# Classes and ranks ahead of a read and a scan, and a second quarter's normalisation ahead of norms and a last addition, in a fused scan, attention and experts kernel

## The chip, the cores and the metric

The kernel runs on one core of one Trainium2 chip. Its engines are TensorE (PE), VectorE (DVE), ScalarE (ACT), GpSimd (POOL) and SyncE (SP), which issues most transfers. The metric is the device time of one execution in microseconds, lower is better, as the median of several runs.

## The reference, cut to what matters

The input is x, 32 sequences of 750 steps and 64 channels. Three state space layers are followed by a linear attention with a quadratic feature map and by a mixture of 16 experts, of which each token uses two. Between the layers the length is halved by pair means.

```python
def _ssm_layer(x, A_log, Dp, W_dbc, W_dt, b_dt):
    A = -jnp.exp(A_log)
    dbc = jnp.einsum('ble,ce->blc', x, W_dbc)
    delta, Bm, Cm = jnp.split(dbc, [DT_RANK, DT_RANK + N_STATE], axis=-1)
    delta = jax.nn.softplus(jnp.einsum('blr,er->ble', delta, W_dt) + b_dt)
    dA = jnp.exp(delta[..., None] * A)
    dBx = (delta * x)[..., None] * Bm[:, :, None, :]
    ...
    y = jnp.einsum('blen,bln->ble', hs, Cm)
    return y + Dp * x
h = _L0_tok_ref(x, ...)
h = h + _L0_attn_ref(_layernorm(h, axis=-1), ...)
h = h + _L0_ffn_ref(_layernorm(h, axis=-1), ...)
```

In the attention, q and k are divided by their norms per head (8 heads of 8), and the products of pairs of their elements are features. The feed-forward is `silu(x w1) * (x w2)` per expert, projected by w3 and weighted by the gate.

## The kernel before

**Tiling.** 128 partitions hold two groups of 64 channels. The state space part is cut into 8 phases (layer and columns) of 4 or 2 units each, 28 units of about 750 columns (numbers 0 to 27). `LAST` is 26, the first unit of the last phase (phase 7, units 26 and 27, the third layer). Every engine runs the same loop, `for n in range(-2, UNITS): period(n)`, then `attention()` and `experts()`, each with its own instructions in the order in which the code is written. No scheduler moves them. Engines wait for each other through counting semaphores (`wait_ge`).

**States.** Of the 64 states of a channel, those whose decay underflows for every time step ("fast") are not scanned: their part is one quadratic product. Two slow ones are scanned. Which are fast depends on the data and is found per phase by a chain across the engines: extremes of the projected step width, then `bounds` and `exponents` on ScalarE, a transpose on PE (`bounds_transposed`), `classes` on VectorE (a maximum, L1477, and two comparisons, L1479 and L1480, which give `fast` and `slow`), `ranks` on PE (L639, L640) and `fast_weights` on ScalarE (L1110), `quadratic` on PE (L645), `ranked_and_quadratic` on VectorE (rank L1484, count L1485, masked matrix L1486), `onehot_of` on ScalarE (L1115, L1117), `picks` on PE (L652) and `picks` on VectorE (L1490), and `spread_weights` on ScalarE. For the last phase all of this from `bounds` on stands in period 25 (in the code `brief(n) == 1`, k == 1).

**A unit on VectorE.** `load(n, j)` (L1517) scales the input of state j in PSUM, `recur(n, j)` (L1524) scans it, `read(n, j)` (L1536) multiplies by the output weights, `product` (L1496), `by_delta` (L1502) and `output` (L1509) make the quadratic part. On ScalarE, `magnitudes` (L1051), `rectified` (L1057), `tails` (L1063), `tails_logarithms` (L1067) and `softplus(n, 2)` make the step width, `decay` (L1091) the decay of a state. PE runs `mixed` (the quadratic part, L534 and L535), `summed` and `weighted_b`.

**The seam to the attention.** The attention takes the 3008 columns of the result in eight steps r of 376 (the change in a few words calls the second of them, r = 1, the second quarter). Its first steps are already done in periods 26 and 27: `first_center` (PE, L792), `first_squares` (ScalarE, L1260), `first_variance` (PE, L804), `first_deviation` (ScalarE, a logarithm L1265 and an exponential L1267), `first_normalized` (VectorE, L1716), `project_qkv` (PE, L825) and `qkv_bias` (VectorE, L1731), four each for a quarter, through two PSUM banks, so that the third projection waits for the first bias. Then come the norms of q and k: `qk_squares` (ScalarE, L1284), `qk_sums` (VectorE, L1741 and L1743), `qk_norms` (ScalarE, L1288 and L1290), `qk_scale` (VectorE, L1750, then k L1751 and q L1752), `k_linear` and `q_linear` (ScalarE, L1296 and L1302). Period 27 does them for quarter 0, and centre, variance, deviation and normalisation for quarter 1. `last_add` (VectorE, L1544) adds the last state of unit 27 into the result.

**Behind period 27** each engine runs `more_slots(7)`: it reads `count` into a register and branches, and only if there are more than two slow states does it loop. On VectorE:

```python
m = v.value_load(count[0:1, p:p + 1], min_val=0, max_val=NS)   # L1550
with v.If(m > STATIC):                                         # L1551
    ...
with v.Else():
    v.sem_inc(more_v, 3 * MORE * U)                            # L1567
```

Then `attention()` begins. PE waits for `last_add` and GpSimd's `more_slots`, then projects quarter 1 (which waits for `first_normalized(1)`) and forms moments(0), for which GpSimd makes the products of k (L2022, released by the scaling of k, L1751) and ScalarE the linear part. VectorE adds the four biases of quarter 1, makes the products of q (L2022 too), and multiplies moments(0) by its weights (L1762). `norm_step` puts a wait for its own operation behind each step of `qk_scale`; the instruction that comes next carries that wait.

## Time and profile before

| | before |
|---|---|
| median of 3 runs | 737.26 us (736.69 to 741.12) |
| profiled execution | 737.14 us, of which span 735.3 us |
| mean granted TensorE clock | 0.952 |
| busy, share of the span | PE 93%, DVE 72%, ACT 59%, POOL 60% |
| chain that ended last, share of the span | PE 44%, DVE 6%, ACT 3%, issue 1%, DMA 1% |
| periods -2 to 27 | up to about 333 us |
| attention | up to about 476 us |
| experts | from there to the end |

Times in the rows are microseconds from the first instruction of the span. "Busy" of PE comes from modelled ends of pipelined matmuls, so a busy PE is not one at its peak. The granted clock of TensorE (PEclk) is 1.0 at 2.4 GHz and 0.5 at 1.2 GHz. In a timeline the bracket behind a row is the idle time of the engine before it and the instruction that ended it; engines whose name ends in q are sequencers, whose register, branch and semaphore instructions don't count as busy. The chain that ended last is followed back from the last instruction, step by step, to what released it.

### The profile page before, as it was taken

To read this page: it belongs to the slowest core of one execution; us is meant where nothing else is said; L and a number is where in the kernel's file an instruction comes from. 1 tells how busy PE (TensorE), PEld (TensorE's weight loads), DVE (VectorE), ACT (ScalarE), POOL (GpSimd) and SP (SyncE) were. 2 spreads that over 40 slices of the span, in tenths; PEclk is the share of its full clock that TensorE was granted. 3 is DMA by queue.
4 is the path that set the end of the run, shared out by engine and by line. 5 is a ranking of instruction groups with operands and counts; after the bars stand their busy time and mean duration, and the time that the engine had idled before them with its cause. 6 is when DMAs were issued, how large, how long until landed. Compare 5 with 4: busy or idle time off the path is not lost.

```text
span 735.3 us, 12090 instructions
## 1 busy us (share of the span) xinstructions
PE 681.2 (93%) x3898; PEld 347.9 (47%) x3898; DVE 529.0 (72%) x837; ACT 432.9 (59%) x795; POOL 441.6 (60%) x410
## 2 busy tenths in 40 slices
PE   8799999999999997756998888899999999999997
PEld 6345454544545443424566655644343434344342
DVE  2479999999999999595468888467572736446371
ACT  4678787878788875633566665356261625345260
POOL 2568887878788876754666666266161735436250
PEclk8689999999999999785999999799999999999999
DMA  6345554435544443115000000099274452718000
GB/s 211 98 109 153 164 169 128 128 96 140 129 132 126 133 116 109 51 35 115 2 1 5 4 4 5 17 211 217 45 161 92 110 117 57 168 36 174 22 1 22
DMA packets 34319, 70.09 MB, mean 95 GB/s; under 512 B 5620, under 2 KB 21448, under 8 KB 33864
## 3 DMA queue, kind: packets, MB, share of 16 engines
q1 hardware_dynamic: 33656, 68.59, 37.6%
q8 instruction: 35, 0.57, 0.3%
q10 hardware_dynamic: 592, 0.63, 0.3%
q14 instruction: 36, 0.29, 0.2%
HBM read 66.77 MB, written 2.43 MB: 94 GB/s over the span
## 4 chain that ended last, share of the span: by engine, by line
PE 44%; DVE 6%; ACT 3%; issue 1%; DMA 1%; POOL 0%; SPq 0%; DVEq 0%; POOLq 0%; ACTq 0%
PE pair L911 22%; PE pair L997 11%; PE pair L825 3%; ACT big L1310 2%; PE pair L874 2%; PE pair L840 2%; PE pair L888 1%; DMA big<-dispatched 1%; PE pair L792 1%; PE pair L850 1%; PE pair L897 1%; PE pair L903 1%; DVE big L1690 1%; DVE big L1691 1%; DVE big L1702 0%
## 5 line engine op out<-in xcount | busy, mean ns | idle before, releaser
L1996 POOL TENSOR_TENSOR hidden<-xs,big 128x502 f32<-128x502 f32 (+1 forms) x96 | 111.7, 1165 | 135.3 <-PE pair L911 116.8
L1377 ACT ACTIVATE tmp<-pair 128x502 f32<-128x502 f32 (+1 forms) x192 | 102.4, 586 | 113.9 <-PE pair L911 113.9
L2022 POOL TENSOR_TENSOR big<-big 94x512 f32<-94x512 f32 (+3 forms) x120 | 89.0, 778 | 44.9 <-DVE big L1751 44.9
L1843 DVE TENSOR_TENSOR big<-pair,tmp 128x502 f32<-128x502 f32 (+1 forms) x144 | 91.2, 675 | 30.6 <-ACT tmp L1377 25.3
L911 PE MATMUL pair<-xs,w 64*128 64x502 f32 (+1 forms) x384 | 98.5, 588 | 0.0
L911 PE MATMUL pair<-hidden,w 64*128 64x502 f32 (+1 forms) x384 | 97.2, 581 | 1.0 <-POOL hidden L1996 0.9
L1524 DVE TENSOR_TENSOR_SCAN pair<-tmp,pair 128x750 f32<-128x750 f32 (+1 forms) x56 | 95.8, 1710 | 1.1 <-ACT tmp L1091 0.7
L1868 POOL TENSOR_TENSOR big<-big,work 128x750 f32<-128x750 f32 (+1 forms) x28 | 45.7, 1633 | 63.9 <-ACT big L1067 63.9
L534 PE MATMUL pair<-big,work 128*128 128x512 f32 x112 | 62.7, 642 | 0.0
L997 PE MATMUL pair<-big,w 128*64 128x502 f32 (+1 forms) x288 | 61.5, 584 | 0.0
L911 PEld LDWEIGHTS pair<-hidden,w 64*128 64x128 f32 x384 | 37.6, 186 | 44.4 <-issue 42.0
L911 PEld LDWEIGHTS pair<-xs,w 64*128 64x128 f32 x384 | 36.4, 186 | 44.5 <-issue 39.6
L1517 DVE TENSOR_TENSOR pair<-pair,big 128x750 f32<-128x750 f32 (+1 forms) x56 | 51.9, 927 | 6.5 <-PE pair L535 6.5
L1836 DVE TENSOR_TENSOR resid<-resid,pair 128x502 f32<-128x502 f32 (+1 forms) x6 | 4.1, 677 | 65.0 <-PE pair L997 65.0
L1871 POOL TENSOR_TENSOR work<-work 128x750 f32<-128x750 f32 (+1 forms) x28 | 46.2, 1650 | 7.4 <-ACT work L1082 7.4
L1091 ACT ACTIVATE tmp<-big,picked 128x749 f32<-128x749 f32 (+2 forms) x56 | 49.2, 908 | 0.1
L1878 POOL TENSOR_TENSOR big<-big 128x750 f32<-128x750 f32 (+1 forms) x28 | 46.7, 1669 | 1.7 <-issue 0.9
L1873 POOL TENSOR_TENSOR big<-big,work 128x750 f32<-128x750 f32 (+1 forms) x28 | 46.0, 1644 | 2.2
L1843 DVE TENSOR_TENSOR hidden<-pair,tmp 128x502 f32<-128x502 f32 (+1 forms) x48 | 30.3, 674 | 14.1 <-PE pair L911 7.2
L997 PEld LDWEIGHTS pair<-big,w 128*64 128x64 f32 x288 | 20.7, 137 | 39.8 <-issue 39.8
L534 PE MATMUL pair<-big,quad 128*128 128x512 f32 x56 | 33.3, 678 | 5.9 <-DVE work L1509 5.3
L619 PE MATMUL pair<-tmp,packed 128*128 128x375 f32 (+1 forms) x96 | 35.7, 493 | 0.0
(202 smaller groups left out, 1316.7 us busy)
## 6 DMA issues: line engine op xcount, KB each, us to landing
spread<-rowsd SPq DMA_DIRECT2D x144, 187.5 KB, 3.8
big<-dispatched SPq DMA_DIRECT2D x40, 502.0 KB, 6.7
big<-in_x SPq DMA_DIRECT2D x12, 375.0 KB, 4.8
spread<-rowsd SPq DMA_DIRECT2D x24, 187.0 KB, 3.7
big<-dispatched SPq DMA_DIRECT2D x8, 498.0 KB, 6.4
w<-in_w SPq DMA_DIRECT2D x5, 512.0 KB, 6.7
big<-in_x SPq DMA_DIRECT2D x1, 1500.0 KB, 7.4
out<-resid SPq DMA_DIRECT2D x8, 187.0 KB, 7.2
```

What stands on the lines that cost most here:

```text
L534: pe.matmul(dst[:, 0:512], lhsT, rhs[:, 0:512], start=True, stop=True)
L911: pe.matmul(dst[:, 0:hi - lo], weights[blk, HID * e:HID * e + HID], x[blk, :], start=True, stop=True)\
L997: mm = pe.matmul(bank[4][64 * b:64 * b + 64, 0:hi - lo], w3[:, e, :], hidT[(2 * expert + b) % FF][:, 0:hi - lo], start=(e == 0), stop=(e = ...
L1091: act.activation(seqs(dA[j], l)[:, :, 1:], seqs(of(delta, n), l)[:, :, 1:], ACT.Exp, scale=picked[p % 2][:, j:j + 1]).then_inc(dk_a, 1)
L1377: act.activation(sT[i % 4][:, 0:w], bank[BANK1[i]][:, 0:w], ACT.Silu).then_inc(silu_a, 1)
L1517: v.tensor_tensor(bu, bu, of(u, n), ALU.mult).then_inc(bu_v, 1)
L1524: v.tensor_tensor_scan(h, dA[j][:, 0:w], h, 0.0, ALU.mult, ALU.add).then_inc(sc_v, 1)
L1843: v.tensor_tensor(hidT[i % FF][:, 0:hi - lo], bank[BANK2[i]][:, 0:hi - lo], sT[i % 4][:, 0:hi - lo], ALU.mult)\
L1871: pool.tensor_tensor(e, e, W[:, 0:w], ALU.subtract).then_inc(cor_g, 1)
L1878: pool.tensor_tensor(of(u, n), of(delta, n), x, ALU.mult).then_inc(u_g, 1)
L1996: pool.tensor_tensor(xw[e % 4][:, 0:hi - lo], xs[:, lo:hi], wx[:, e, 0:hi - lo], ALU.mult)\
L2022: ins = eng.tensor_tensor(dst.rearrange("p u (h f) -> p u h f", f=HF)[:, :, :, at:at + m], t[:, :, :, 0:m], t[:, :, :, k:D], ALU.mult)
```

## The change

Nothing is added or removed: the same instructions on the same data, in another order on VectorE and ScalarE. PE, GpSimd and SyncE are untouched. In period 25 VectorE does `classes(7)` ahead of `read(25, 0)` and `ranked_and_quadratic(7)` ahead of `recur(25, 1)`. In period 27 ScalarE does `first_deviation(1)` ahead of `qk_norms(0)`, and VectorE `first_normalized(1)` ahead of `last_add()` and `qk_scale(0)`.

```diff
 # ScalarE, period(n)
                 elif n == LAST + 1:
                     qk_squares(0)
                     first_squares(1)
+                    first_deviation(1)
                     qk_norms(0)
-                    first_deviation(1)
                     k_linear(0)
 # VectorE, period(n)
                 if q == 1:
                     smallest_delta(p)
+                if k == 1:
+                    classes(NP - 1)
                 if here:
                     read(n, 0)
                 if n == LAST + 1:
                     qkv_bias(0, 2)
                     qkv_bias(0, 3)
                 if k == 1:
-                    classes(NP - 1)
+                    ranked_and_quadratic(NP - 1)
                 elif nxt and q != 0 and n != LAST:
                     by_delta(n + 1)
...
                 if k == 0:
                     extremes(NP - 1)
-                elif k == 1:
-                    ranked_and_quadratic(NP - 1)
...
                 if n + 1 == UNITS:
                     qk_sums(0)
+                    first_normalized(1)
                     last_add()
                     qk_scale(0)
-                    first_normalized(1)
```

VectorE in period 25, from the load of the second state to the copy of the picks: `pair` is PSUM, `tmp` the decay, `spread` the output weights, `amx`, `fast`, `slow`, `rank`, `count` and `quad` the small tensors of the chain (L1524 is the scan), and behind "waits" stand the semaphores.

```order
 L1517 TENSOR_TENSOR pair<-pair,big 128x748 [waits u_g,b_p]
-L1536 TENSOR_TENSOR work<-pair,spread 128x748 [waits pl_p,sc_v,c_d10]
 L1477 TENSOR_REDUCE amx<-pair 64x1 [waits dec_p]
 L1479 TENSOR_SCALAR fast<-amx 64x1 [waits dec_v]
 L1480 TENSOR_SCALAR slow<-amx 64x1
-L1524 SCALAR_TENSOR_TENSOR pair<-tmp,pair 128x748 [waits bu_v,dk_a]
+L1536 TENSOR_TENSOR work<-pair,spread 128x748 [waits pl_p,sc_v,c_d10]
 L1484 SCALAR_TENSOR_TENSOR rank<-fast,pair 64x1 [waits dec_p]
 L1485 CAST count<-pair 1x1
 L1486 TENSOR_TENSOR quad<-pair,packed 128x128
+L1524 SCALAR_TENSOR_TENSOR pair<-tmp,pair 128x748 [waits bu_v,dk_a]
```

The classes move over the first read, and the rank with its count and mask over the second scan.

VectorE at the end of period 27 and in `more_slots(7)`: `nrm_v` counts the steps of the norms on VectorE, `dev1_a` those of the deviation on ScalarE.

```order
 L1743 TENSOR_TENSOR big<-big,floor 94x128 [waits nrm_v]
-L1544 TENSOR_TENSOR resid<-resid,work 128x4x187 [waits hc_v,yp_g,nrm_v]
+L1716 TENSOR_TENSOR big<-pair,big 128x376 [waits dev1_a,nrm_v]
+L1544 TENSOR_TENSOR resid<-resid,work 128x4x187 [waits hc_v,yp_g]
 L1750 TENSOR_TENSOR big<-big,fscale 94x128 [waits nrm_a]
 L1751 TENSOR_TENSOR big<-big 94x8x8x8 [waits nrm_v]
 L1752 TENSOR_TENSOR big<-big 94x8x8x8 [waits nrm_v]
-L1716 TENSOR_TENSOR big<-pair,big 128x376 [waits dev1_a,nrm_v]
-L1550 TENSOR_LOAD count
```

The normalisation (L1716) moves ahead of the last addition (L1544); the read of `count` now stands behind the scaling of q (L1752) and carries the wait for it.

ScalarE in period 27: the deviation is L1265 and L1267, the norms are L1288 and L1290.

```order
 L1260 ACTIVATE big<-pair 128x376 [waits var1_p,cen1_p]
+L1265 ACTIVATE big<-pair,eps 128x376 [waits qkv_p,var1_p]
+L1267 ACTIVATE big<-big 128x376 [waits dev1_a]
 L1288 ACTIVATE big<-big 94x128 [waits nrm_v]
 L1290 ACTIVATE big<-big 94x128 [waits nrm_a]
-L1265 ACTIVATE big<-pair,eps 128x376 [waits qkv_p,var1_p]
-L1267 ACTIVATE big<-big 128x376 [waits dev1_a]
 L1296 ACTIVATE big<-big 94x64x9 [waits ones_g,nrm_v]
```

The two operations of the deviation move over the two of the norms.

## Rows read from the trace of the kernel before

**Rows 1.** The chain that ended last, in order of time: start us, us, what.
```profile
333.10 4.79 PE pair L825 x8
...
337.92 0.05 DVE big L1731
...
338.39 3.09 DVE big L2022 x8
```

**Rows 2.** Timeline of VectorE, period 25: start, us, operation [idle before <-releaser].
```profile
292.91 0.93 DVE L1536 TENSOR_TENSOR work<-pair,spread 128x748 f32<-128x748 f32 x1
293.76 0.27 DVE L1477 TENSOR_REDUCE amx<-pair 64x1 f32<-64x128 f32 x1
...
294.13 0.14 DVE L1480 TENSOR_SCALAR slow<-amx 64x1 f32<-64x1 f32 x1
294.19 1.70 DVE L1524 TENSOR_TENSOR_SCAN pair<-tmp,pair 128x748 f32<-128x748 f32 x1
295.81 0.14 DVE L1484 SCALAR_TENSOR_TENSOR rank<-fast,pair 64x1 f32<-64x1 f32 x1
...
298.54 0.36 DVE L1490 COPY picked<-pair 128x192 f32<-128x192 f32 x1 [1.50 <-PE pair L652]
```

**Rows 3.** Timeline of ScalarE, period 25.
```profile
293.17 0.83 ACT L1063 ACTIVATE work<-work 128x748 f32<-128x748 f32 x1
294.30 0.40 ACT L1110 ACTIVATE wBTf<-wBT,fast 64x128 f32<-64x128 f32 x1 [0.31 <-DVE slow L1480]
```

**Rows 4.** Timeline of TensorE, period 25.
```profile
294.76 0.49 PE L645 MATMUL pair<-wCT,wBTf 64*128 64x128 f32 x2
296.99 0.66 PE L652 MATMUL pair<-onehot,AT 64*128 64x64 f32 x2 [1.75 <-ACT onehot L1117]
```

**Rows 5.** Timeline of TensorE, period 27 and the start of the attention.
```profile
322.63 1.50 PE L825 MATMUL pair<-wqkv,big 128*94 128x384 f32 x4 [1.27 <-DVE big L1731]
...
327.07 1.62 PE L804 MATMUL pair<-big,averaging 128*128 128x376 f32 x2 [2.31 <-ACT big L1260]
...
337.81 0.83 PE L840 MATMUL pair<-big 94*32 94x90 f32 x32
```

**Rows 6.** Timeline of ScalarE, period 27.
```profile
330.24 0.55 ACT L1265 ACTIVATE big<-pair,eps 128x376 f32<-128x376 f32 x1
330.83 0.52 ACT L1267 ACTIVATE big<-big 128x376 f32<-128x376 f32 x1
```

**Rows 7.** Timeline of VectorE, period 27 and the start of the attention.
```profile
329.69 0.94 DVE L1544 TENSOR_TENSOR resid<-resid,work 128x748 f32<-128x748 f32 x1
...
330.86 0.69 DVE L1751 TENSOR_TENSOR big<-big 94x512 f32<-94x512 f32 x1
...
332.30 0.55 DVE L1716 TENSOR_TENSOR big<-pair,big 128x376 f32<-128x376 f32 x1
334.77 0.55 DVE L1731 TENSOR_TENSOR big<-pair,bqkv 94x384 f32<-94x384 f32 x1 [1.93 <-PE pair L825]
```

**Rows 8.** Lines 1550 and 1567, 300:306 and 330:336; durations ns, first start.
```profile
L1550 DVEq TENSOR_LOAD <-count x1: 302/302/302, 301.3 to 301.3; - x1
...
L1567 DVEq EVENT_SEMAPHORE  x1: 21/21/21, 302.2 to 302.2; - x1
...
L1550 DVEq TENSOR_LOAD <-count x1: 307/307/307, 332.3 to 332.3; - x1
...
L1567 DVEq EVENT_SEMAPHORE  x1: 21/21/21, 333.4 to 333.4; - x1
```

**Rows 9.** Windows: length; busy PE, PEld, DVE, ACT, POOL; PEclk; DMA.
```profile
310.00:313.00 3.00, 3.00 (x6) 1.57 (x6) 1.76 (x3) 0.57 (x1) 2.92 (x2) 0.50 0.24 80
337.00:341.00 4.00, 1.65 (x35) 0.84 (x33) 3.63 (x8) 0.00 (x0) 0.64 (x2) 0.93 0.98 211
341.00:351.00 10.00, 8.56 (x89) 6.58 (x89) 4.25 (x10) 4.48 (x10) 3.25 (x4) 0.51 0.03 7
```

**Rows 10.** Timeline of GpSimd, the start of the attention.
```profile
331.62 6.02 POOL L2022 TENSOR_TENSOR big<-big 94x512 f32<-94x512 f32 x8 [0.60 <-DVE big L1751]
```

## The prediction, made before the changed kernel ran

> **What bounds the kernel now.** I began with the page: PE is by far the busiest engine and has the largest share of the chain that ended last (the table ahead), so what PE waits for between its matmuls counts. Then I took the chain in order of time around the two places that the change touches. At the second place it goes from VectorE into TensorE and back: the second quarter's projections (L825) at 333.10, the last of their biases (L1731) at 337.92, VectorE's products (L2022) at 338.39 [rows 1]. What matters there is when the last of the four biases can start, and not when any engine gets free before. The first place lies ahead of the part that this view follows back, so I read it in the timelines of VectorE, ScalarE and TensorE [rows 2 to 4]: PE sat idle 1.75 us before the picks (L652, 296.99), on ScalarE's one-hot (L1117), and VectorE in turn 1.50 us before its copy of the picks (L1490), on PE. So the path through period 25 is classes, ScalarE, PE's picks, and then the first product of the next unit, which stands behind them on PE.
>
> **Part 1, classes and ranks earlier (period 25).** Before, VectorE starts read(25, 0) at 292.91, the classes (L1477) at 293.76, and the last of these (L1480) at 294.13, so `slow` is ready at 294.27 [rows 2]. With the classes ahead of the read they start at 292.91, 0.85 us earlier, and `slow` is ready at 294.27 - 0.85 = 293.42. Who uses it: ScalarE's fast_weights (L1110). It ran at 294.30, but the tails in front of it (L1063, 293.17 and 0.83 long) ended at 294.00 [rows 3]. ScalarE therefore can take up only 294.30 - 294.01 = 0.29 us of the 0.85. Behind fast_weights ScalarE has rectified(26), a logarithm and the one-hot, and its timeline shows no idle time between them; the one-hot releases PE's picks at 296.99 [rows 4]. All of it moves by the 0.29.
>
> The rank comes after PE's quadratic product (L645), which waits for fast_weights: 0.49 us from 294.76, so from 294.47 to 294.96 in the new order [rows 4]. VectorE fills the time with the read (293.4 to 294.3), waits some 0.7 us, does rank, count and mask (L1484 at 295.81, and 0.32 us with the two behind it [rows 2]) from 295.0 to 295.3, and starts the scan at 295.33 in place of 294.19. That is 1.14 us later. The scan lasts 1.70 and the second read 0.93 like the first, so VectorE is through at 297.95, and the copy of the picks, which PE allows at 298.54 - 0.29 = 298.25, still finds it free [rows 2]. The cover is thin (0.3 us), and if it were gone each 0.1 us of it would be 0.1 us on the path. The rank, which the one-hot needs about one microsecond before PE's picks at 296.7, is ready at 295.2. I count **-0.29 us** (bounds: 0, if the copy is met by the later scan; -0.85, if ScalarE were not in the way, which its row excludes).
>
> **Part 2, the second quarter's normalisation earlier (period 27).** ScalarE no longer holds the deviation behind the norms. PE's variance ends at 327.07 + 1.62 = 328.69 [rows 5]; the logarithm is 0.55 long and its exponential 0.52 [rows 6], so the deviation is there at 329.85, when VectorE has just become free (its next operation began at 329.69 [rows 7]). VectorE then runs, with the durations of its rows, successive ones overlapping by 0.08 where nothing is waited for [rows 7]: normalisation (L1716, 0.55) 329.88 to 330.43; last_add (L1544, 0.94) 330.35 to 331.29; the scaling by constants from 331.2 to 331.5; L1751 (0.69) 331.52 to 332.21; L1752, of the same size, 332.24 to 332.93. The norms move back on ScalarE by 0.1 us and are ready at 330.5, before 331.2. So last_add and the k and q scalings end 0.66 us later than before, and the normalisation 2.4 us earlier.
>
> PE starts the projections when both normalisation and last_add are done. Before, that was 332.85 and PE began 0.25 us later, at 333.10 [rows 1, 7]; now it is 331.29, and PE begins at 331.55 to 331.65: **1.5 us earlier**. That is the gain that the order seems to offer.
>
> It doesn't reach the biases. The order of VectorE shows what is late next: the read of `count` (L1550) now stands right behind L1752 and waits for it. Before, it stood behind an operation that it didn't wait for, and ran at 332.3 while L1716 was still at work; the record behind the branch (L1567) came at 333.4 [rows 8], 1.1 us from the first, all of it in VectorE's idle time of 1.93 us before the bias at 334.77 [rows 7]. Now the read can start at 332.95, the branch is through at 334.1, and the first bias, whose projection PE has had ready since 333.2, starts at about 334.25: 0.5 us earlier, not 1.5. The projections go through two banks: the third one waits for the first bias (334.25 + 0.55 = 334.80), the fourth for the second. So PE stands still for nearly half a microsecond after the second projection, begins the third at about 334.95, and the last two projections are four matmuls: 1.50 us at full clock [rows 5], and at half clock 2.9, twice that less what overlaps (the eight took 4.79, part of it at full clock [rows 1]). The last bias starts between 334.95 + 1.5 = 336.5 and 334.95 + 2.9 = 337.85, against 337.92 before. The gain of part 2 is then 0.1 to 1.4 us. Before, the granted clock rose during the last of the eight (0.50 at first, 0.93 in 337 to 341 [rows 9]); if it rises at about the same place, only the last matmuls are fast and the bias starts at 337.5. I take **-0.4 us**.
>
> At the end of the phase before, the record behind the same branch came 0.9 us after the read of `count` (301.3 to 302.2), here 1.1 us [rows 8], so the block isn't of one length; with 0.9 part 2 would be 0.2 us better. The Trainium skill (Runtime: NRT & Kernel Launch, section on instruction fetch mechanics) states that a taken branch whose target is not in the loaded pages stalls the sequencer for a fetch. The two lengths agree with it; by it the stall stays with the place of the branch in the program, and the sum goes by the 1.1 us.
>
> GpSimd waits for the k scaling: its products began at 331.62, 0.07 after L1751, and end 6.02 us later [rows 10]. They move by 0.66 to 332.28, end at 338.3, and moments(0) on PE ends by 339.2 (0.83 us from 337.81 before [rows 5]) or by 339.8 at half clock. VectorE asks for it after its own products, 3.09 us from 338.39 before [rows 1], so not ahead of 340.1. Hidden. SP's weight loads and GpSimd's memsets start 0.7 us later on last_add, and the weights are first used in the feed-forward part.
>
> **Sum.** Profiled execution 737.14 us (span 735.3 and 1.8 around it), 0.12 below the median of the runs, 737.26. Parts: -0.29 - 0.4 = -0.7. Behind it lies a stretch that PE runs at half clock, 341 to 351 (0.51, PE busy 8.56 of 10 us [rows 9]). Where PE is the bound and the clock rises at a given moment rather than at a given matmul, work that is brought forward by 0.7 us at half clock is worth 0.35 us at full clock. I count about -0.6 in all: 736.5 for a profiled execution, **736.7 us** as a median.
>
> **Rivals.**
> - *The early start comes through.* VectorE's block of branch and registers is not in the way, or the clock rises by the fourth matmul: part 2 is -1.4, the sum -1.7, 735.5 us. For it: PE is free at 331.6 and its input there. Against it: the wait on the read of `count` in the new order, and 1.1 us of block. Chance 0.14.
> - *Nothing is left.* The half clock holds through the eight projections (part 2 is -0.1) and gives back part of the rest: 737.1 us. For it: the low end above. Chance 0.26.
> - *Slower.* PE now does its projections in two pieces with a pause, and pauses again up to 338.3 for GpSimd's products. One mechanism would turn the sign: the granted clock gets back to full later in the stretch behind them. One more half-clock stretch of the smallest size in the trace (3 us, 310 to 313, PE busy throughout [rows 9]) costs 1.5 us, since the same work takes half of it at full clock; less the 0.7 that is +0.8, 738.1 us. It decides from 1.4 us of added half clock on. For it: PE fell back after 337 to 341, where it was busy 1.65 of 4 us [rows 9]. Chance 0.16.
> - *My forecast*, -0.2 to -1.2 us: 0.44.
>
> **Numbers.** The range takes in the early start and the slower case: 735.3 to 738.2 us. About 1%, 7 us, is what a measurement of this kernel can tell from no change, and no case comes near it: faster by over 1% 0.01, within 1% 0.97, slower 0.02.
>
> **What would show it.** After the change: the picks on PE 0.3 us earlier against the classes' period; VectorE idle for some 0.7 us before the rank; PE's projections at about 331.3 (0.29 less than above), and a gap after the fourth matmul; the read of `count` behind L1752 and the first bias 1.1 to 1.3 us after it; the last bias 0.3 to 1 us earlier than 337.92. I am wrong if the first bias follows its projection at once, if the copy of the picks waits for VectorE, or if the granted clock of 341 to 351 changes by more than a tenth.

## The result, and the profile after

| | before | after |
|---|---|---|
| first comparison, median of 20 runs | 737.45 us (736.17 to 743.41) | 734.14 us (725.08 to 743.29) |
| its ratio | | 0.9905 [0.9882, 0.9928] |
| the same kernel again, three times, 12 runs each | 30 to 35 runs beside each | ratios 0.9982 [0.9958, 1.0005], 0.9973 [0.9943, 1.0003], 0.9980 [0.9953, 1.0007] |
| all runs together | 165 runs: mean 738.1, median 737.5 | 56 runs: mean 735.8, median 736.8 |
| profiled execution | 737.14 us, span 735.3, clock 0.952 | 731.84 us, span 730.0, clock 0.966 |

The ratio 0.9905 leaves out executions more than 1.5% above the fastest one of the same kernel; the changed kernel had a few at 725 us, so that this cuts its upper half and nothing of before. Over all runs the ratio of the means is 0.997 (0.9954 to 0.9982 by resampling the 56 and the 165 runs), so 2.3 us, and the medians differ by 0.7 us. What stands out is the spread: 12 of 56 runs of the changed kernel are under 733 us, and 1 of 165 of before; nine of the 12 are in the first comparison.

The chain that ended last, in the profiled execution of the changed kernel (start us, us, what), answers to [rows 1]:

```profile
324.63 0.94 DVE resid L1544
...
325.61 2.89 PE pair L825 x4
...
329.24 1.51 PE pair L825 x4
...
331.25 3.96 DVE big L2022 x8
```

TensorE now starts on `last_add` (324.63 + 0.94), does the first two projections (four matmuls), waits for the first bias (328.54) and does the other two in half the time, 1.51 against 2.89 us: the granted clock rose between them. VectorE's products last 3.96 us, not 3.09.

Period 25 on VectorE and ScalarE (start, us, operation, idle before), against [rows 2] and [rows 3]:

```profile
286.43 0.14 DVE L1468 TENSOR_REDUCE low<-pair 128x1 f32<-128x2 f32 x1
...
289.38 0.28 DVE L1477 TENSOR_REDUCE amx<-pair 64x1 f32<-64x128 f32 x1
...
289.83 0.92 DVE L1536 TENSOR_TENSOR work<-pair,spread 128x748 f32<-128x748 f32 x1
292.01 0.15 DVE L1484 SCALAR_TENSOR_TENSOR rank<-fast,pair 64x1 f32<-64x1 f32 x1 [1.26 <-PE pair L645]
...
294.14 0.94 DVE L1536 TENSOR_TENSOR work<-pair,spread 128x748 f32<-128x748 f32 x1
294.99 0.35 DVE L1490 COPY picked<-pair 128x192 f32<-128x192 f32 x1
```

```profile
290.01 0.83 ACT L1063 ACTIVATE work<-work 128x748 f32<-128x748 f32 x1
290.75 0.39 ACT L1110 ACTIVATE wBTf<-wBT,fast 64x128 f32<-64x128 f32 x1
```

The classes stand ahead of the read, fast_weights follows the tails without a gap (the old order does so too, in every profile but that of before: see the experiments), the rank waits 1.26 us for the quadratic product, and the copy of the picks starts right behind the second read.

Period 27 on VectorE, GpSimd's products and TensorE's variance and moments(0), against [rows 5, 7, 10]:

```profile
322.60 1.21 DVE L1741 TENSOR_REDUCE big<-big 94x128 f32<-94x1024 f32 x1
...
324.16 0.55 DVE L1716 TENSOR_TENSOR big<-pair,big 128x376 f32<-128x376 f32 x1
...
326.51 0.69 DVE L1752 TENSOR_TENSOR big<-big 94x512 f32<-94x512 f32 x1
328.54 1.02 DVE L1731 TENSOR_TENSOR big<-pair,bqkv 94x384 f32<-94x384 f32 x2 [1.34 <-PE pair L825]
```

```profile
326.56 6.85 POOL L2022 TENSOR_TENSOR big<-big 94x512 f32<-94x512 f32 x8 [0.59 <-DVE big L1751]
```

```profile
321.54 0.90 PE L804 MATMUL pair<-big,averaging 128*128 128x376 f32 x2 [2.31 <-ACT big L1260]
...
333.46 0.83 PE L840 MATMUL pair<-big 94*32 94x90 f32 x32 [2.72 <-POOL big L2022]
```

And the read of `count` with the record behind its branch (durations in ns, first start), against [rows 8]:

```profile
L1550 DVEq TENSOR_LOAD <-count x1: 306/306/306, 327.2 to 327.2; - x1
...
L1567 DVEq EVENT_SEMAPHORE  x1: 21/21/21, 328.4 to 328.4; - x1
```

The read starts when L1752 ends (326.51 + 0.69 = 327.20), the record behind the branch comes 1.2 us later, and the first bias at 328.54, 1.34 us after L1752.

**Where the 5.3 us between the two profiles lie.** I cut each trace at records of VectorE that all kernels have: the lowest step width of the last phase (L1468), the start of the sums (L1741), the third multiplication of moments (L1762), and the last L1836. In brackets stand the microseconds at half clock (1.2 GHz) in the piece.

| kernel | to L1468 | to L1741 | to third L1762 | to last L1836 | start of last L1836 |
|---|---|---|---|---|---|
| before | 289.6 (24) | 38.5 (15) | 30.2 (19) | 372.6 (10) | 730.9 |
| before_again | 288.8 (17) | 38.0 (17) | 30.0 (17) | 377.3 (17) | 734.0 |
| after | 286.4 (10) | 36.2 (11) | 28.4 (13) | 374.2 (14) | 725.2 |
| after_again | 289.9 (20) | 38.3 (14) | 29.9 (20) | 372.6 (10) | 730.8 |
| after_4 | 289.6 (20) | 38.1 (11) | 30.2 (23) | 372.6 (10) | 730.5 |
| p1_only | 285.9 (14) | 36.6 (17) | 29.1 (14) | 372.6 (10) | 724.2 |
| p2_only | 287.0 (14) | 36.0 (11) | 28.4 (13) | 378.0 (20) | 729.4 |
| p2_only_2 | 289.7 (20) | 38.3 (14) | 29.9 (20) | 372.6 (10) | 730.5 |
| light_before | 289.6 (20) | 36.7 (7) | 27.2 (0) | 372.5 (7) | 726.1 |
| light_p1 | 288.8 (14) | 36.6 (10) | 27.2 (0) | 372.4 (7) | 725.0 |

Of the 5.7 us between the first and the third row, 3.2 lie ahead of the first instruction that moved, 2.3 and 1.8 in the two pieces that the change touches, and 1.6 us are lost again behind them. The granted clock shows it too (windows: length; busy us of PE, PEld, DVE, ACT, POOL; granted clock; DMA). Before, in its first profile:

```profile
5.00:45.00 40.00, 33.57 (x147) 18.09 (x145) 17.99 (x36) 24.32 (x42) 17.45 (x11) 0.70 0.50 153
...
286.00:351.00 65.00, 43.97 (x210) 23.55 (x208) 45.99 (x70) 29.65 (x54) 36.79 (x40) 0.74 0.28 69
```

Before, profiled again:

```profile
5.00:45.00 40.00, 31.78 (x147) 16.60 (x146) 18.80 (x41) 24.33 (x42) 16.48 (x11) 0.79 0.51 153
...
286.00:351.00 65.00, 44.14 (x219) 24.49 (x219) 45.41 (x70) 29.99 (x57) 37.42 (x41) 0.74 0.28 69
```

After:

```profile
5.00:45.00 40.00, 31.32 (x157) 16.84 (x155) 20.62 (x44) 24.71 (x44) 18.08 (x12) 0.87 0.50 155
...
286.00:351.00 65.00, 44.09 (x291) 24.90 (x292) 45.83 (x69) 33.53 (x64) 42.11 (x47) 0.82 0.28 69
```

In 5 to 45 us, where the order is the same in all of them, the granted clock is 0.70, 0.79 and 0.87; in 286 to 351 it is 0.74, 0.74 and 0.82. The lengths of the pieces follow it: of the 5.3 us between the two profiles at least the 3.2 us ahead of L1468 can't come from the change.

### The profile page after: what moved, and what is told of

It is laid out like the page before. It is cut to its first block, busy times and chain, and to the rows that moved or that the text cites. A ratio compares the mean times of both kernels' runs of the same rounds, so it can differ in the third digit from the quotient of the medians.

```text
span 730.0 us, 12090 instructions
## 1 busy us (share of the span) xinstructions
PE 672.7 (92%) x3898; PEld 344.3 (47%) x3898; DVE 529.9 (73%) x837; ACT 433.4 (59%) x795; POOL 442.9 (61%) x410
## 3 DMA queue, kind: packets, MB, share of 16 engines
q1 hardware_dynamic: 33656, 68.59, 38.5%
## 4 chain that ended last, share of the span: by engine, by line
PE 44%; DVE 6%; ACT 3%; issue 1%; DMA 1%; POOL 0%; SPq 0%; DVEq 0%; POOLq 0%; ACTq 0%
PE pair L911 22%; PE pair L997 11%; PE pair L825 3%; PE pair L874 2%; ACT big L1310 2%; PE pair L840 2%; DMA big<-dispatched 1%; PE pair L792 1%; PE pair L888 1%; PE pair L850 1%; PE pair L897 1%; PE pair L903 1%; DVE big L2022 1%; DVE big L1690 1%; DVE big L1691 1%
## 5 line engine op out<-in xcount | busy, mean ns | idle before, releaser
L2022 POOL TENSOR_TENSOR big<-big 94x512 f32<-94x512 f32 (+3 forms) x120 | 89.9, 786 | 41.9 <-DVE big L1751 41.9
L1524 DVE TENSOR_TENSOR_SCAN pair<-tmp,pair 128x750 f32<-128x750 f32 (+1 forms) x56 | 95.8, 1710 | 1.2 <-ACT tmp L1091 0.9
L1836 DVE TENSOR_TENSOR resid<-resid,pair 128x502 f32<-128x502 f32 (+1 forms) x6 | 4.1, 677 | 65.0 <-PE pair L997 65.0
```

The costliest lines, as they stand in the source:

```text
L1524: v.tensor_tensor_scan(h, dA[j][:, 0:w], h, 0.0, ALU.mult, ALU.add).then_inc(sc_v, 1)
L2022: ins = eng.tensor_tensor(dst.rearrange("p u (h f) -> p u h f", f=HF)[:, :, :, at:at + m], t[:, :, :, 0:m], t[:, :, :, k:D], ALU.mult)
```

## The experiments

**The kernels of before and after again.** No edit.

> The kernel before, once more, with a profile of its own. Theory 'order' (the moves themselves shorten the path by some 7 us): this kernel stays within 736 to 743 us, and its first 290 us, which the change does not touch, are as long as in the changed kernel. Theory 'clock' (the moves shorten the path by 1 to 2 us, the rest of the difference is how long TensorE's granted clock was 0.50, in stretches before the change too): the first 290 us differ between profiles of one and the same kernel by up to 3.5 us, and time follows the mean granted clock: about 6 us for 0.008 of clock, at half a microsecond for each one at half clock.

> The changed kernel, once more. Order: 725 to 734 us in nearly every run, ratio 0.990. Clock: the same wide scatter as in its first 20 runs, 725 to 743 us, with the fast ones at a mean clock above 0.96 and those around 0.952 at 737 us, that is at the time of the kernel before at the same clock.

> The changed kernel a third time, since its first 20 runs (ratio 0.990) and the 12 of its repeat (0.998) disagree by more than their intervals. If the moves are worth 7 us (order), this one comes out near 0.990 again and every run under 735. If they are worth about 1 us and the rest is where the half clock falls, which differs from execution to execution (clock), the ratio is between 0.993 and 1.000, single runs lie anywhere from 725 to 743 us, and over all runs the time at an equal mean clock is 1 us below before.

before_again: median 737.65 us, ratio 1.0014 [0.9989, 1.0039]. after_again: 737.09 us, 728.97 to 738.94. after_3: 736.86 us, 731.71 to 745.87. The first ratio did not repeat. For every run but the 20 of before in the first comparison the mean granted clock is recorded, and from it follows the time at half clock, 2 x (1 - clock) x span. Over 237 runs of before, after and the two parts alone the time rises by 0.36 us per us at half clock (standard error 0.01; the residuals have a spread of 1.2 us). At the same half-clock time the changed kernel is 1.1 us under before (0.2). One cut that shows it without a fit: at a mean clock of 0.9535 to 0.9575 lie 25 runs after with a mean of 736.7 us and 69 before with 737.2; at 0.9575 to 0.9625 it is 734.3 (7 runs) against 735.8 (23). The other 1.2 us of the difference of the means come from less half clock, 64.1 us (standard error 1.3) against 67.4 (0.5). So "clock" holds and "order", as a direct 7 us, falls. The smaller share of half clock lies in the first set (59.9 us): the three later sets have 65.2, 67.3 and 66.5.

**One part alone.** p1_only is the change without its hunks on `first_deviation` and `first_normalized`, p2_only has only these.

> Only the first part (classes and rank earlier in period 25). By the prediction's step it is worth 0.29 us, limited by the tails on ScalarE. Order: all of the difference of 7 us is shared between the parts, so several us here. Clock: the direct part is 0.3 us in the trace from the smallest step width to the picks on PE; the mean of the runs falls only as far as the granted clock rises.

> Only the second part (deviation and normalisation of r = 1 earlier in period 27). By the prediction: projections 1.5 us earlier, first bias 0.5 us earlier because the read of count waits for L1752 and the block behind it takes 1.1 us, last bias 0.1 to 1.4 us earlier. Order: several us. Clock: 0.1 to 1.4 us in the trace around the place, with the rest of the time going by the granted clock.

p1_only: median 737.32 us, ratio 0.9995 [0.9970, 1.0021]; at equal half clock 0.2 us under before (0.35). p2_only: 735.80 us, 0.9980 [0.9960, 1.0000], and in the repeat below 736.90 us, 0.9974 [0.9951, 0.9997]; at equal half clock 1.1 us under before (0.26). In both profiles of part 2 alone the first bias comes 5.94 us after the start of the sums, in place of 6.65.

**Fillers that hold the clock.** TensorE gets small matmuls whose results nobody uses, in the profile of warm_before 15 of them up to 47 us, 45 in 284 to 326 us, and 11 at 335 us in front of `moments_turned`; the diff is cut and shows some of them. `ident` and `blocks` are constants, and no one reads the bank that the small matmuls write to before it is written anew.

```diff
+            def fill(b, count):
+                for _ in range(count):
+                    pe.matmul(bank[b][:, 0:128], ident, blocks, start=True, stop=True)
...
                 if k == 1:
                     bounds_transposed(NP - 1)
+                    fill(1, 5)
                     ranks(NP - 1)
                     quadratic(NP - 1)
+                    fill(1, 6)
                     picks(NP - 1)
...
                     first_center(1)
+                    fill(1, 7)
                     first_variance(1)
+                    pe.wait_ge(hc_v, STATIC * (UNITS - 1) + 1)
+                    fill(3, 11)
```

> The order of before, with small matmuls on constants (128 columns, results never read) put where TensorE idles: 11 in the first 40 us, 45 in 286 to 342 us. They take away the suspected cause, the fall of the granted clock, not a wait. Clock: TensorE stays at full clock from 286 to 351 us, where the kernel before spent 34 us at half; with the 0.36 us per microsecond at half clock that the 103 timed runs so far show, that is 12 us, and some more from the start: 722 to 728 us, and less scatter. Order: the clock is a bystander, TensorE idles there anyway, 736 to 738 us.

> The changed order with the same fillers. Clock: what is left of the difference to warm_before is the direct effect of the moves, 0.3 us of part 1 and 0.5 to 1.1 us of part 2, so 0.5 to 1.5 us less than warm_before, in the medians too. Order: still 3 to 7 us less than warm_before.

warm_before: 735.18 us, 0.9969 [0.9937, 1.0001]. warm_after: 738.51 us, 0.9995 [0.9975, 1.0015]. Both expectations of size missed. The clock did what was meant (in the piece from L1468 to the third L1762 of warm_before 7 us at half clock in place of 34), but the kernel lost time elsewhere. Between the first and the second L1762 it takes 6.7 us against 4.6, where the 11 fillers stand. From L1468 to the copy of the picks it takes 10.5 us against 8.9, and 1.4 us of that is a wait of ScalarE in front of the magnitudes for the transfer of their input; all three warm kernels have this wait (1.35 to 1.39 us), the others have between none and 0.41, and why is not shown. So I cut the fillers to 2 to 8 at each place (light: 3, 2, 2, 5, 2, 5, 8, 2, 2) and left the first 47 us alone.

> The order of before with fillers cut to fit TensorE's idle time: 2 to 8 small matmuls on constants (their results never read) at nine places between 286 and 342 us, none in the first 40 us. In warm_before 6 fillers in front of the picks and 11 in front of the turned moments ran 2 us beyond the idle time, which ate what the full clock gave. Clock: now the half clock in 286 to 351 us shrinks from 34 us to under 15 us and the fillers cost nothing: 3 to 6 us less than before. Order: no change, 737 us.

> The changed order with the same small fillers. Clock: 0.5 to 1.5 us less than light_before in the stretch from L1468 of the last phase to the third moments, where both are at nearly full clock; 731 to 735 us in the median. Order: 3 to 7 us less than light_before.

light_before: 731.62 us, 0.9909 [0.9879, 0.9938], under before by more than its interval, with not one instruction of the change moved. light_after: 734.15 us, 0.9943 [0.9918, 0.9967]: it was expected ahead of light_before and is not. Its runs were longer at half clock, too (51.3 us in the mean against 45.1 over both sets of light_before), and its profile has 21 us of it from L1468 to the third L1762 against 7, so that the two were not both at nearly full clock. Window view of light_before, same columns as above:

```profile
5.00:45.00 40.00, 32.42 (x148) 17.09 (x147) 18.20 (x39) 24.32 (x42) 17.65 (x12) 0.74 0.51 154
...
286.00:351.00 65.00, 46.61 (x323) 29.38 (x321) 47.09 (x72) 33.38 (x64) 41.04 (x45) 0.95 0.28 70
```

The first window is as slow as ever (0.74), the second at 0.95. VectorE and GpSimd of light_before at the seam to the attention (18 lines are added ahead of them, so L1759 is L1741, L1749 is L1731, L2040 is L2022 and L1780 is L1762):

```profile
326.35 1.20 DVE L1759 TENSOR_REDUCE big<-big 94x128 f32<-94x1024 f32 x1
...
332.29 1.13 DVE L1749 TENSOR_TENSOR big<-pair,bqkv 94x384 f32<-94x384 f32 x2 [1.22 <-PE pair L839]
...
335.00 3.58 DVE L2040 TENSOR_TENSOR big<-big 94x512 f32<-94x512 f32 x8
338.50 0.33 DVE L1780 TENSOR_TENSOR big<-pair,featw 128x180 f32<-128x180 f32 x1
```

```profile
329.85 6.91 POOL L2040 TENSOR_TENSOR big<-big 94x512 f32<-94x512 f32 x8 [0.59 <-DVE big L1769]
```

With TensorE at full clock the old order has its first bias at 332.29 - 326.35 = 5.94 us after the sums, which is what the changed order has (328.54 - 322.60 = 5.94), and its last bias at 8.18 us, as the changed kernel. Its first L1762 stands at 12.15 us, that of the changed kernel at 12.54. With the last bias equal, the changed order loses 0.4 us behind it: the scaling of k, which starts GpSimd, is 0.45 us later, so that more of GpSimd's products lies beside VectorE's (6.91 and 3.58 us here, 6.85 and 3.96 there). That the changed order loses wherever the clock is full is not shown: no profile has it at full clock throughout. The changed kernel was at half clock up to 6.6 us after the sums, and light_after (12.71) and warm_after (12.69) from 7.3 and 7.2 us after them.

**The wait on the read of `count`.**

```diff
             def norm_step(r, i, ins):
                 ins.then_inc(nrm_v, 1)
-                v.wait_ge(nrm_v, r * NRV + i)
+                if (r, i) != (0, 5):
+                    v.wait_ge(nrm_v, r * NRV + i)
...
             def q_products(r):
+                v.wait_ge(nrm_v, r * NRV + 5)
```

> The changed kernel with the same shift of the wait and no fillers. The first bias of r = 1 starts 5.2 to 5.5 us after L1741 in place of 5.94. In the time 0.3 to 0.7 us less than the changed kernel at the same granted clock, which is below the scatter of its runs.

> warm_after with the wait for the scaling of q moved from behind it to the products of q that need it, so that the read of count no longer waits for L1752. If the block of read and branch is what holds the first bias of r = 1 (5.94 us after the start of the sums L1741, where the projection was ready 0.7 us before), the bias now starts 0.4 to 0.7 us earlier against L1741 and the last one at least 0.3 us earlier. If the block does not matter, nothing moves.

After_free on VectorE and GpSimd (from here L1742 is the sums, L2024 the products, L1764 the multiplication of moments(0)):

```profile
326.12 1.21 DVE L1742 TENSOR_REDUCE big<-big 94x128 f32<-94x1024 f32 x1
...
331.34 1.25 DVE L1731 TENSOR_TENSOR big<-pair,bqkv 94x384 f32<-94x384 f32 x2 [0.63 <-PE pair L825]
...
334.21 4.39 DVE L2024 TENSOR_TENSOR big<-big 94x512 f32<-94x512 f32 x8
338.78 0.34 DVE L1764 TENSOR_TENSOR big<-pair,featw 128x180 f32<-128x180 f32 x1 [0.19 <-PE pair L840]
```

```profile
330.07 7.16 POOL L2024 TENSOR_TENSOR big<-big 94x512 f32<-94x512 f32 x8 [0.59 <-DVE big L1752]
```

The first bias comes 331.34 - 326.12 = 5.22 us after the sums, in place of 5.94, and in warm_free 5.21: the block of read and branch was what held it, as predicted. It brought hardly anything further on. GpSimd's and VectorE's products now lie 3.0 us beside each other and both stretch, to 7.16 and 4.39 us, so that VectorE's end 12.48 us after the sums. L1764 then waits 0.19 us for TensorE's moments(0), which wait for GpSimd and ran at half clock here (1.43 us, against 0.83 in the changed kernel): it starts at 12.67 us, against 12.54. The time: after_free had 10 runs between 726.13 and 745.54 us, median 741.92, ratio 0.9905 [0.9848, 0.9962] by its fastest runs, which says nothing. The expected 0.3 to 0.7 us less at the same granted clock missed: at equal half clock these runs lie 0.7 us above before and so 1.8 above the changed kernel (their mean is uncertain by 0.65), and the traces don't say why. warm_free: 738.23 us, 1.0005 [0.9977, 1.0033].

**The scaling of k first.** `qk_scale` in two, k ahead of `last_add()`, q behind the second bias of r = 1.

> The changed kernel with the scaling of k ahead of last_add and the scaling of q behind the second bias of r = 1. GpSimd's products of k start 0.9 us earlier against L1741 (3.0 in place of 3.95), so that less of them lies beside VectorE's products of q; the read of count waits for nothing late. If the shared work of the two engines is what stretches both (6.02 to 6.85 us and 3.09 to 3.97 us in the changed kernel), the products of GpSimd are back to 6.0 to 6.4 us and the first moments (L1762) start 0.2 to 0.8 us earlier than 12.54 us after L1741. In the time within 1 us of the changed kernel.

```profile
330.35 5.97 POOL L2027 TENSOR_TENSOR big<-big 94x512 f32<-94x512 f32 x8
```

k_first: 738.25 us, 1.0009 [0.9981, 1.0037]. GpSimd's products were back to 5.97 us, but they didn't start earlier (4.59 us after L1741, not 3.0), since GpSimd clears `kvm` first, behind its own wait for `last_add`. L1762 came at 13.43 us, so the expected gain missed. The profile was at half clock here, so that VectorE's products were late and overlapped little anyway.

**More runs, and part 1 alone at full clock.**

> The changed kernel a fourth time. If the low tail (clock above 0.9625, under 733 us) belongs to the order, 2 to 5 of the 12 runs are in it, and the mean is 1 to 4 us under that of before in the same job. If it was the draw of the first set, none or one of 12, and the mean is 1 us under before.

> Part 2 alone, again. If the tail comes from part 2 (its moves lie where TensorE's half-clock stretch of 24 or 34 us is decided), 2 to 4 of 12 runs are in it; if it takes both parts, none.

> The order of before with the small fillers, again: the version that came out fastest (0.991). If that is the clock and not the draw, the ratio is 0.988 to 0.994 again and most runs are under 734 us.

> Part 1 with the small fillers and the old order of part 2. Two profiles with the clock at full say that part 1 is worth 0.34 us from L1468 to the copy of the picks (8.84 to 8.50) and that part 2 then loses: first bias at 5.94 us after L1741 in both orders, first moments 12.15 us before and 12.54 to 12.7 changed. So light_p1 should show 8.5 and 12.15 and be at or 0.3 us under light_before in time, the fastest of all within what the runs can tell. If part 2 gains at full clock too, it is slower than light_after by some 0.5 us.

after_4: 737.10 us, one of 12 runs under 733. p2_only_2: 736.90 us, none. light_before_2: 733.93 us, 0.9945 [0.9912, 0.9977], with six of 12 runs under 734, a little less than expected. light_p1: 731.76 us, 0.9926 [0.9896, 0.9956]; its fillers are those of light_before. Both light kernels without part 2 are faster than before and can't be told from each other (means 733.1 of 22 runs and 732.8 of 12). light_p1 has L1762 at 12.15 us, as expected; its 8.77 us to the copy of the picks missed the 8.5, and the next rows show what that length goes by.

The profiles of after_4 and p2_only_2 differ in part 1 alone, and in both the clock fell at the same place (295.7 and 295.8 us). after_4, VectorE and ScalarE (L1051 is the magnitudes, the step ahead of the tails):

```profile
289.64 0.14 DVE L1468 TENSOR_REDUCE low<-pair 128x1 f32<-128x2 f32 x1
...
292.47 0.28 DVE L1477 TENSOR_REDUCE amx<-pair 64x1 f32<-64x128 f32 x1
...
298.12 0.36 DVE L1490 COPY picked<-pair 128x192 f32<-128x192 f32 x1 [0.20 <-PE pair L652]
```

```profile
292.12 1.01 ACT L1051 ACTIVATE work<-spread,packed,wdtc 128x748 f32<-128x748 f32 x1
...
293.90 0.38 ACT L1110 ACTIVATE wBTf<-wBT,fast 64x128 f32<-64x128 f32 x1
```

p2_only_2:

```profile
289.69 0.14 DVE L1468 TENSOR_REDUCE low<-pair 128x1 f32<-128x2 f32 x1
...
293.36 0.28 DVE L1477 TENSOR_REDUCE amx<-pair 64x1 f32<-64x128 f32 x1
...
298.46 0.36 DVE L1490 COPY picked<-pair 128x192 f32<-128x192 f32 x1 [1.82 <-PE pair L652]
```

```profile
292.47 1.01 ACT L1051 ACTIVATE work<-spread,packed,wdtc 128x748 f32<-128x748 f32 x1 [0.33 <-DMA spread<-rowsd]
...
294.25 0.39 ACT L1110 ACTIVATE wBTf<-wBT,fast 64x128 f32<-64x128 f32 x1
```

From L1468 to the copy of the picks it is 298.12 - 289.64 = 8.48 against 298.46 - 289.69 = 8.77 us, which looks like the forecast 0.29. It isn't part 1. In p2_only_2 fast_weights (L1110) follows the tails without a gap, so the classes were not late in the old order either; the 0.3 us is ScalarE's wait for the transfer in front of L1051. after_again, with part 1, has the same wait (0.37 us) and 8.81 us. From L1051 to the copy it is 6.00 us in after_4 and 5.99 in p2_only_2; in five of the six profiles of the old order without the heavy fillers it is 5.99 or 6.00, and in the nine with part 1 6.00 to 6.03. light_p1 is one of these: 0.30 us of its 8.77 is that wait.

The sixth is the profile from which the forecast was made, with 298.54 - 292.12 = 6.42 us. There VectorE had been held up ahead of the read (TensorE, then VectorE):

```profile
289.23 2.00 PE L534 MATMUL pair<-big,work 128*128 128x512 f32 x2
...
292.06 0.94 DVE L1517 TENSOR_TENSOR pair<-pair,big 128x748 f32<-128x748 f32 x1 [0.36 <-PE pair L535]
```

The quadratic part of the unit ran at half clock (2.00 us, against 1.13 in after_4), the load waited 0.36 us for it, and the classes came late enough to hold ScalarE. Against that profile after_4 gains 298.54 - 298.12 = 0.42 us, with L1468 and L1051 at the same times in both. So part 1 is worth 0.4 us where the half clock falls on this quadratic part, and nothing in the other five. after_3, with part 1, had the half clock at that place too, and shows 6.00 us.

And the end of the seam in after_4, changed order, at half clock from the sums to L1762:

```profile
327.71 1.21 DVE L1741 TENSOR_REDUCE big<-big 94x128 f32<-94x1024 f32 x1
...
333.91 1.02 DVE L1731 TENSOR_TENSOR big<-pair,bqkv 94x384 f32<-94x384 f32 x2 [1.34 <-PE pair L825]
336.21 0.55 DVE L1731 TENSOR_TENSOR big<-pair,bqkv 94x384 f32<-94x384 f32 x1 [1.28 <-PE pair L825]
337.49 0.56 DVE L1731 TENSOR_TENSOR big<-pair,bqkv 94x384 f32<-94x384 f32 x1 [0.72 <-PE pair L825]
337.97 3.09 DVE L2022 TENSOR_TENSOR big<-big 94x512 f32<-94x512 f32 x8
340.97 0.34 DVE L1762 TENSOR_TENSOR big<-pair,featw 128x180 f32<-128x180 f32 x1
```

```profile
331.93 6.02 POOL L2022 TENSOR_TENSOR big<-big 94x512 f32<-94x512 f32 x8 [0.59 <-DVE big L1751]
```

The biases start 6.20, 6.67, 8.50 and 9.78 us after the sums and L1762 13.26. Before these were 6.65, 7.85, 9.13, 9.79 and 13.27 (sums at 328.13):

```profile
337.26 1.21 DVE L1731 TENSOR_TENSOR big<-pair,bqkv 94x384 f32<-94x384 f32 x2 [0.72 <-PE pair L825]
```

Up to the third bias both ran at half clock, and there the changed order is 0.6 us ahead. The last biases come out equal since the clock of before had risen by then (0.93 in 337 to 341 [rows 9], 0.50 in after_4). The old order at half clock throughout is in no profile; with the 1.28 us from third to fourth bias of after_4 its last one would stand near 10.4 us, an estimate.

## Why the prediction was wrong

**The time.** 736.7 us was forecast with 735.3 to 738.2. The first comparison gave 734.14, outside, and the profiled execution moved by 5.3 us where 0.6 was forecast. The step that failed is the sum's treatment of the clock: it took the half-clock stretches of one trace as part of the program ("PE runs at half clock, 341 to 351") and let the moves cost or save within them, with one extra stretch as the slower rival. The runs showed that these stretches differ between executions of the same instructions, already in the first 45 us: ahead of L1468 there are 10 us at half clock in one profile and 24 in another. At 0.36 us each, 14 us are 5 us of time, more than all the moves together. One of the forecast's own signs of being wrong appeared with it: the granted clock of 341 to 351 was 0.91 in the profile after, not 0.51 (and 0.53 in after_4). The range needed this scatter, and its low side needed the case that a stretch is missing, not only one that is added. Within 1% was right for every comparison; the median of all 56 runs, 736.8, lies in the range, that of the first 20 doesn't.

**Part 1.** Classes 0.85 us earlier: 0.83 (2.83 us from L1468 to L1477 in after_4, 3.66 in p2_only_2). The -0.29 us is the same failure in small: ScalarE's gap of 0.31 us in front of fast_weights [rows 3] was taken as a part of the program, and it stood there only because the half clock had fallen on the quadratic part ahead. Where it does, the gain is 0.4, since fast_weights starts at 293.90, before the tails' recorded end of 294.00; in five of six profiles it is nothing. VectorE idle 0.7 us before the rank: 1.26 us in the profile after, where the quadratic product (L645) ran at half clock (0.79 against 0.49 us), and 1.02 in after_4 at full clock, since the load did not wait for PE. The cover of the copy of the picks, said to be thin with 0.3 us, was used up in the profile after: the copy starts at the end of the second read (294.14 + 0.94), which the prediction had named as a sign of being wrong. It cost 0.03 us at most (6.03 against 6.00 from L1051).

**Part 2.** Projections 1.5 us earlier: 325.61 is 3.0 us after the sums, 333.10 was 4.97, so 2.0 us; after_4, where the variance ran at half clock throughout, has its first bias 0.26 us later than the profile after. The read of `count` behind L1752, and 1.3 us from there to the first bias: right, 1.34. First bias 0.5 us earlier: 0.45 to 0.71. That this wait is the cause was shown by after_free. Last bias 0.1 to 1.4 us earlier with 0.4 taken: in the profiles it is 0 to 0.3 where the clock has not risen by the last projections (9.51 to 9.78 us after the sums, against 9.79) and 1.6 where it has by the third (8.18). Most of the 1.6 is the clock's and not the order's, as the old order has 8.18 too at full clock (light_before). Like with like, at half clock up to the third bias, the order is worth 0.6 us there.

**GpSimd was called hidden, and is so only in part.** Its end stayed hidden in the profile after (moments(0) ended at 333.46 + 0.83 = 334.29, L1762 started at 335.14), but not its effect on VectorE. The prediction let its products keep their 6.02 us and VectorE's their 3.09. Once the last bias is early the two overlap, in either order, and both grow: 6.85 and 3.96 us in the profile after, 6.91 and 3.58 in light_before, 7.16 and 4.39 in after_free, and 6.02 and 3.09 in after_4, where they lie one behind the other. Of the 1.6 us (9.79 - 8.18) by which the last bias is earlier in the profile after, 0.7 arrive at L1762 (13.27 - 12.54). Each of these operations reads two inputs in SBUF. The Trainium skill (SBUF — State Buffer, section Who interferes with whom) states that a VectorE instruction with two SBUF inputs contends with a GpSimd instruction that reads SBUF, through a port that they share. The traces agree, with the four pairs of numbers above.

**The rivals.** "The early start comes through" had 735.5 us: its time was nearest to the first comparison, by luck, since its mechanism did not happen (the wait on the read was there, 1.34 us). "Nothing is left" is what the profile of after_4 shows at the last bias. "Slower" named the right cause, the clock, with the wrong sign for the profile compared.

**What stays open.** Nine of the first 20 runs of the changed kernel were under 733 us and one in each of three later sets of 12, with the kernel the same. In the same first comparison none of 20 runs of before was there. I can't say what made that set of executions favourable, nor whether the order makes such executions likelier; p1_only and p2_only have one in 12 and one in 24. The repeats ran on three chips, and which one the first comparison ran on is not on record. All four sets of the changed kernel agree on about 1 us less at equal half clock (1.0 to 1.4), and on the clock as the carrier of the rest. Where that 1 us lies is only in part found: at like half clock the traces show 0.3 to 0.4 us at the first L1762 (12.54 against 12.94 in p1_only, 13.00 in after_again against 13.27 in before).

## What to carry to other kernels

Where a profile shows the granted clock of TensorE falling in places where it waits, profile the unchanged kernel a second and a third time before pricing a change of 1 us, and compare runs at equal mean clock. A few small matmuls in these waits, fewer than the idle time at half clock holds, brought more than the reordering (0.991 to 0.995, against 0.997). Before a wait in one profile is called the price of an order, look for it in a second one: the 0.31 us that part 1 was to remove stood in one profile of six. When an operation is moved away from the end of a block, look at what the next instruction now waits for: here it was a register read and a branch of 1.1 us, which had been free as long as the read did not have to wait for the instruction in front of it.

## What the runs showed of the hardware that I had not expected

- The first 290 us of the same program took 285.9 to 290.2 us in the fifteen profiles without fillers in the first 280 us, with 10 to 24 us at half clock.
- Between executions of one kernel a microsecond more at half clock goes with 0.36 us of time, not 0.5; that part of it passes while TensorE waits is the likely reason, not tested. Removing it by fillers brought less: the two sets of light_before had 22 us less of it and took 5.0 us less (45.1 against 67.4 us, means 733.1 and 738.1), 0.22 us for each.
- Fillers help only within the idle time: warm_before had 3 us at half clock from L1468 to L1741 and light_before 7, and yet they took 36.8 and 36.7 us (in warm_before 1.4 us of it is the wait for the transfer), and the 11 in front of `moments_turned` made that place 2.1 us longer.
- VectorE and GpSimd, both on operations with two SBUF inputs, stretched each other's eight products from 3.09 to 4.39 us and from 6.02 to 7.16 us, with 3.0 us beside each other.
- The transfer that ScalarE needs for the last phase's magnitudes was in time in some profiles and 0.2 to 0.4 us late in others of the same kernel (none in light_before_2, 0.41 us in light_before).
